# Two of eight FFN chunks convolved on TensorE in 64x64 tiles, in place of one in 128x128

## The chip, the cores and the metric

The kernel runs on one core of one Trainium2 chip. The metric is the time of one execution on the device in microseconds; a kernel's time is the median of its runs. The profile is of one such execution, taken by the hardware profiler. PE is TensorE's matmuls, PEld its weight loads, DVE is VectorE, ACT ScalarE, POOL GpSimd, SP SyncE.

## What is computed

A one-layer language model tower over 8 sequences of 512 tokens, with 256 channels: an embedding chosen by the bracket depth at each token, causal attention with 16 heads, and a quantised feed-forward block with a depthwise convolution. The part that the change touches is the last:

```python
def depthwise_conv1d(x_bcl, w, b):
    y = jax.lax.conv_general_dilated(x_bcl, w, window_strides=(1,), padding=[(1, 1)],
                                     dimension_numbers=('NCH', 'OIH', 'NCH'), feature_group_count=x_bcl.shape[1])
    return y + b[None, :, None]
h = bit_linear(x, w1)                                  # 256 -> 1024 channels
h = depthwise_conv1d(h.transpose(0, 2, 1), conv_w, conv_b)   # three taps along the sequence
h = h.transpose(0, 2, 1)
h = jax.nn.silu(h)
return bit_linear(h, w2)                               # 1024 -> 256 channels
```

`bit_linear` rounds each token's row to 8 bits by the row's largest magnitude, and the weights to -1, 0, 1 times a scale. So the second one can start only when the largest of all 1024 hidden values of a token is known.

## The kernel before

The program is written engine by engine, each engine's instructions in a fixed order, with semaphores between them. After an attention phase of some 104 us comes the FFN, one sequence (here called a batch) after the other. The 1024 hidden channels are 8 chunks of 128 channels on partitions, with 512 tokens along the free dimension, and the stages of up to four batches are interleaved in a loop body called `feed` on every engine (TensorE L582, ScalarE L889, GpSimd L1155, VectorE L1486).

For one batch b the work is this:

- `expand(b, c)` on TensorE (L501): four f16 matmuls of 512 columns put chunk c into PSUM bank c % 4, so chunks c and c + 4 share a bank. An expansion waits until the chunk that was in its bank four expansions ago has been read by all its readers.
- Chunks 0 to 6 are convolved off TensorE. ScalarE writes the middle tap plus bias to `pre` (`middle_tap`, L826). For chunks 2 to 6 ScalarE also writes the left tap to a side buffer (`left_tap`, L817) and GpSimd adds it (`add_side`, L1127); for chunks 0 and 1 (and chunk 6 of the last batch) VectorE adds the left tap (`left_outer`, L1417). VectorE adds the right tap for all seven (`right_outer`, L1423). ScalarE's `silu` (L841) then takes two chunks at a time, and chunk 6 alone.
- Chunk 7 is convolved on TensorE. ScalarE copies it to SBUF (`copy_last`, L835), and `convolve` (L523) runs three f32 matmuls over it with diagonal 128x128 matrices of the three taps (`tap_diag`, filled once by `diagonals`, L1340), the outer ones shifted by one column. The result goes back to bank 3, and `silu_last` (L858) reads it there.
- `find_top` on VectorE (L1433) takes the largest magnitude per token over a partition's chunks, when all silus are done. `turn_top` (L534) transposes it on TensorE, `hidden_scale` (L1442) reduces it, `spread_scale` (L544) spreads the scale, ScalarE copies it (`copy_scale`, L867), and VectorE (`round_hidden`, L1464) and GpSimd (`round_pooled`, L1134) round the hidden values.
- `contract` on TensorE (L560) multiplies with w2, 16 matmuls for each half; `put_o` (L879) copies a half out, and `finish` (L1147) adds the residual.

In `feed(i)` TensorE transposes the maxima of batch i + 1, expands chunks 6 and 7 of batch i + 2, spreads the scale, expands chunk 0 of batch i + 3, convolves chunk 7 of batch i + 2, and expands chunks 1 and 2 of batch i + 3; the half contractions stand around chunks 3 to 5. In the text an expansion or a tap is called by its chunk: left tap 2 is `left_tap(b, 2)`.

Of the kernel before, what the change touches and what calls it, by code (L numbers as in the profile page):

```python
# [14 lines left out]
P = 128  # L15
# [11 lines left out]
VC = HC - 1  # L27
POOL_PAIR = 0
SIDE = (2, 3, 4, 5, 6)
PLAIN = (0, 1)  # L30


def on_side(b, c):

    return c in SIDE and (b, c) != (B - 1, VC - 1)

# [63 lines left out]
def build(nc, x, level_emb, w_attn, w_proj, w1, conv_w, conv_b, w2, cf, ck, out):  # L100
    with ExitStack() as ctx:
# [91 lines left out]
        def pair(r, q):  # L193
# [11 lines left out]
        side += [r2[:, :], marks[:, :, :].rearrange("p g t -> p (g t)").bitcast(F32),  # L205
                 counts[:, :, :].rearrange("p g t -> p (g t)").bitcast(F32)]
# [22 lines left out]
        tap_left = {c: sem(f"tap_left_{c}") for c in PLAIN + (VC - 1,)}  # L229
# [58 lines left out]
        def _(pe):  # L288
# [212 lines left out]
            def expand(b, c):  # L501
# [21 lines left out]
            def convolve(b):  # L523

                pe.wait_ge(s["p_copied"], b + 1)
                if b == 0:
                    pe.wait_ge(s["conv_ready"], 4)
# [54 lines left out]
            def feed(i, par):  # L582
# [4 lines left out]
                if live[2]:  # L587
                    for c in range(3, 6):
                        expand(i + 2, c)
# [15 lines left out]
                if live[3]:  # L605
                    expand(i + 3, 1)
                    expand(i + 3, 2)
# [42 lines left out]
            expand(2, 2)  # L650
# [7 lines left out]
            pe.wait_ge(s["silu_last"], B)  # L658
# [10 lines left out]
        def _(act):  # L669
# [156 lines left out]
            def middle_tap(b, c):  # L826
# [4 lines left out]
                wait(act, silu_ready[(c // 2 + 2) % 4], b + c // 4)  # L831
# [3 lines left out]
            def copy_last(b):  # L835

                act.wait_ge(p_psum[VC], b + 1)
                wait(act, s["conv_psum"], b)
                nc.scalar.activation(p_copy[:, :], bank[VC % 4][:, :], ACT.Copy).then_inc(s["p_copied"], 1)

            def silu(b, r, q):  # L841
# [4 lines left out]
                for c in range(2 * q, min(2 * q + 2, VC)):  # L846
                    act.wait_ge(tap_right[c], b + 1)
                    if on_side(b, c):
                        act.wait_ge(side_added[c], b + 1)
# [5 lines left out]
                n = min(2, VC - 2 * q)  # L855
                nc.scalar.activation(pair(r, q)[:, 0:n, :], pre[:, k:k + n, :], ACT.Silu).then_inc(silu_ready[q], 1)  # L856

            def silu_last(b, r):  # L858

                if b < 2:  # L860
# [3 lines left out]
                nc.scalar.activation(pair(r, HC // 2 - 1)[:, 1, :], bank[VC % 4][:, :], ACT.Silu,  # L864
                                     bias=cb[:, VC:HC]).then_inc(s["silu_last"], 1)
# [23 lines left out]
            def feed(i, par):  # L889
# [24 lines left out]
                if live[3]:  # L914
# [31 lines left out]
            left_tap(0, 6)  # L946
# [5 lines left out]
            copy_last(0)  # L952
            silu(0, 0, 2)
            middle_tap(0, 6)
# [7 lines left out]
            silu(0, 0, 3)  # L962
            silu_last(0, 0)
# [23 lines left out]
            left_tap(1, 6)  # L987
            copy_last(1)
            layer_norm(B - 1, 1)
            middle_tap(1, 6)  # L990
# [6 lines left out]
            silu_last(1, 1)  # L997
            round_up(B - 1, 0)
            silu(1, 1, 3)
# [12 lines left out]
            copy_last(2)  # L1012
            copy_scale(1)
            left_tap(2, 6)
            silu(2, 0, 1)
            middle_tap(2, 6)
# [4 lines left out]
            silu_last(B - 1, 1)  # L1021
            silu(B - 1, 1, 3)
# [9 lines left out]
        def _(pool):  # L1032
# [122 lines left out]
            def feed(i, par):  # L1155

                live = stages(i)
                if live[3]:
                    for c in range(2, 7):
                        if on_side(i + 3, c):  # L1160
                            add_side(i + 3, c)
# [15 lines left out]
            add_side(0, 6)  # L1177
# [11 lines left out]
            add_side(1, 6)  # L1189
            round_pooled(0, 0)  # L1190
            quantise(B - 1)
            for c in range(2, 7):
# [12 lines left out]
        def _(dve):  # L1205
# [217 lines left out]
            def right_outer(b, c):  # L1423
# [4 lines left out]
                elif not on_side(b, c):  # L1428
                    dve.wait_ge(tap_left[c], 1)
# [3 lines left out]
            def find_top(b, r):  # L1433

                for q in range(HC // 2):
                    dve.wait_ge(silu_ready[q], b + 1)
                dve.wait_ge(s["silu_last"], b + 1)
# [48 lines left out]
            def feed(i, par):  # L1486
# [49 lines left out]
            right_outer(0, 6)  # L1536
# [20 lines left out]
            right_outer(1, 6)  # L1557
# [53 lines left out]
```

## Time and profile before

| | us |
|---|---|
| median of three runs | 255.68 |
| their range | 254.3 to 255.7 |
| the profiled execution | 254.88 |
| its span, from the first to the last instruction | 253.1 |

Some 1.8 us of an execution lie outside the span. The span is the time between the first and the last instruction of the program in the trace; a row's start is counted from the beginning of the span. The busy time of an engine is the union of its instructions, without waits and instructions that only set registers or issue transfers; matmuls are pipelined, so their records overlap, and a record lasts longer than the time until the next one can begin. In the chain, each step was released by the one before it.

### The profile page before, as it was taken

How to read it: one execution, taken by the hardware profiler on the slowest of the kernel's cores; microseconds unless marked ns; L12 is line 12 of the kernel's file. 1: busy time of each engine (PE TensorE's matmuls, PEld its weight loads, DVE VectorE, ACT ScalarE, POOL GpSimd, SP SyncE). 2: the span in 40 equal slices, each digit the busy share in tenths (PEclk: the TensorE clock that was granted, in tenths of full speed). 3: DMA queues.
4: the chain of work that ended last, by engine and by line, in shares of the span. 5: the costliest groups of instructions: out<-in, count | busy, mean ns of one | idle time of the engine just before them, and what ended most of it. 6: DMA issues, size and time to landing. Idle time of an engine off the chain costs nothing.

```text
span 253.1 us, 4258 instructions
## 1 busy us (share of the span) xinstructions
PE 234.8 (93%) x1383; PEld 152.7 (60%) x1391; DVE 219.4 (87%) x384; ACT 208.1 (82%) x362; POOL 172.6 (68%) x162
## 2 busy tenths in 40 slices
PE   7988899999999999999999778989899898998984
PEld 4743487777777777478666344555545555464863
DVE  3888889897878787495899899999999999999976
ACT  4665865868687878899999999999999999999720
POOL 5044524588989896797658968768579584877950
PEclk9999999999999999999999999999999999999999
DMA  6900000004040404004012040040202002020144
GB/s 184 383 2 3 1 0 3 1 0 85 0 84 3 84 0 85 0 1 83 3 37 46 3 85 0 0 83 4 83 0 74 13 0 83 3 83 0 36 135 166
DMA packets 22230, 12.26 MB, mean 48 GB/s; under 512 B 17232, under 2 KB 21584, under 8 KB 21952
## 3 DMA queue, kind: packets, MB, share of 16 engines
q1 hardware_dynamic: 22208, 11.99, 17.5%
q8 instruction: 11, 0.18, 0.3%
q14 instruction: 11, 0.09, 0.1%
HBM read 3.60 MB, written 4.19 MB: 31 GB/s over the span
## 4 chain that ended last, share of the span: by engine, by line
PE 38%; DVE 29%; ACT 19%; issue 9%; POOL 2%; DMA 1%; ACTq 0%; DVEq 0%; SPq 0%; another core or an unknown queue 0%
DVE r L1440 11%; PE bank L421 10%; PE bank L518 9%; ACT hid L856 5%; PE bank L398 4%; ACT xn L743 4%; ACT pre L832 4%; PE bank L570 3%; PE bank L541 2%; DVE pre L1420 2%; DVE stats L1300 2%; POOL st L1078 2%; PE bank L419 2%; DVE bank L1268 2%; DVE hid_q L1482 1%
## 5 line engine op out<-in xcount | busy, mean ns | idle before, releaser
L518 PE MATMUL bank<-xs_t,w1t 128*128 128x512 f16 x256 | 60.9, 379 | 1.1 <-ACT hid L864 0.9
L1430 DVE SCALAR_TENSOR_TENSOR pre<-bank,cws,pre 128x511 f32<-128x511 f32 x56 | 39.9, 740 | 4.0 <-ACT pre L832 3.6
L1131 POOL TENSOR_TENSOR pre<-pre,wa 128x511 f32<-128x511 f32 x24 | 30.0, 1273 | 19.5 <-DVE pre L1430 19.5
L832 ACT ACTIVATE pre<-bank,cb,cws 128x512 f32<-128x512 f32 x56 | 42.6, 794 | 0.7
L518 PEld LDWEIGHTS bank<-xs_t,w1t 128*128 128x128 f16 x256 | 24.0, 98 | 30.4 <-issue 4.8
L1071 POOL TENSOR_TENSOR hid<-hid,count 128x1024 f32<-128x1024 f32 x15 | 35.1, 2357 | 7.4 <-ACT hid L721 7.4
L1440 DVE TENSOR_REDUCE r<-hid 128x512 f32<-128x4096 f32 x8 | 35.4, 4419 | 0.3 <-issue 0.3
L398 PEld LDWEIGHTS bank<-v_blk,hid 128*128 128x128 f32 x256 | 31.0, 192 | 4.9 <-DVE y_norm L1288 3.4
L856 ACT ACTIVATE hid<-pre 128x1024 f32<-128x1024 f32 (+1 forms) x32 | 33.7, 1052 | 0.3 <-POOL pre L1131 0.3
L421 PE MATMUL bank<-wp,y_t 128*128 128x256 f32 x128 | 32.0, 380 | 0.0
L398 PE MATMUL bank<-v_blk,hid 128*128 128x68 f32 x256 | 31.4, 274 | 0.5 <-DVE y_norm L1288 0.3
L721 ACT ACTIVATE hid<-bank 128x512 f32<-128x512 f32 x32 | 17.4, 589 | 9.7 <-PE bank L382 9.6
L421 PEld LDWEIGHTS bank<-wp,y_t 128*128 128x128 f32 x128 | 21.9, 191 | 4.6
L1092 POOL TENSOR_SCALAR xq<-xr,st 128x256 f32<-128x256 f32 x32 | 14.9, 480 | 8.1 <-ACT xr L756 7.8
L1268 DVE TENSOR_REDUCE row_max<-bank 128x16 f32<-128x512 f32 x24 | 15.7, 681 | 4.9 <-PE bank L361 4.4
L294 PE MATMUL bank<-ones 128*128 128x256 bf16 x104 | 17.1, 312 | 1.8 <-POOL round_col L1035 1.0
L743 ACT ACTIVATE xn<-h,st 128x256 f32<-128x256 f32 x32 | 17.4, 597 | 1.2 <-POOL st L1080 1.1
L1078 POOL TENSOR_TENSOR st<-st,minus_half 128x4 f32<-128x4 f32 x8 | 8.5, 1068 | 14.0 <-DVE st L1312 14.0
L756 ACT ACTIVATE xr<-xn,round_col,st 128x256 f32<-128x256 f32 x32 | 17.7, 600 | 0.2
L1105 POOL TENSOR_TENSOR x_half<-xq,x_half 128x1024 f16<-128x1024 f32 x8 | 17.1, 2135 | 0.2
L823 ACT ACTIVATE wa<-bank,cws 128x511 f32<-128x511 f32 x24 | 16.7, 695 | 0.1
L570 PE MATMUL bank<-w2t,y_norm 128*128 128x256 f16 x128 | 15.1, 273 | 0.0
(165 smaller groups left out, 494.7 us busy)
## 6 DMA issues: line engine op xcount, KB each, us to landing
out<-h SPq DMA_DIRECT2D x7, 512.0 KB, 2.9
hid<-in_w SPq DMA_DIRECT2D x2, 1024.0 KB, 7.7
wa<-in_w_attn SPq DMA_DIRECT2D x1, 768.0 KB, 4.6
wp<-in_w_proj SPq DMA_DIRECT2D x1, 256.0 KB, 8.9
out<-h SPq DMA_DIRECT2D x1, 256.0 KB, 2.1
out<-h SPq DMA_DIRECT2D x2, 128.0 KB, 2.0
shared<-in_emb SPq DMA_DIRECT2D x1, 128.0 KB, 2.1
r<-in_ck SPq DMA_DIRECT2D x2, 64.0 KB, 2.0
```

The source lines that it names most:

```text
L398: mm = nc.tensor.matmul(bank[4 + t % 2][:, c * w:(c + 1) * w], expo[r][:, c, t * P:(t + 1) * P], v_blk[:, c, :], start=True, stop=True)
L421: mm = nc.tensor.matmul(o, y_t[:, u, t, j, :], wp[:, j, :], start=False, stop=(j == DC - 1))
L518: mm = nc.tensor.matmul(bank[c % 4][:, :], w1t[:, j, c * P:(c + 1) * P], xs_t[:, b, a, :, j, :], start=(j == 0 and a == 0), stop=(j == DC ...
L570: mm = nc.tensor.matmul(o, rounded(r, c, t), w2t[:, c, :], start=(c == 0), stop=(c == HC - 1))
L743: nc.scalar.activation(xn[:, t, 0:D], at(h1, b, t, slice(None)), ACT.Identity, bias=st[:, 6, t:t + 1], scale=st[:, 5, t:t + 1]).then_inc(s ...
L832: nc.scalar.activation(pre[:, c % 4, :], bank[c % 4][:, :], ACT.Identity, bias=cb[:, c:c + 1], scale=cws[:, c, 1:2]).then_inc(tap_mid[c], 1)
L856: nc.scalar.activation(pair(r, q)[:, 0:n, :], pre[:, k:k + n, :], ACT.Silu).then_inc(silu_ready[q], 1)
L1071: nc.gpsimd.tensor_tensor(e, e, count[:, r:r + 1, :].broadcast_to([P, 2, T]), ALU.mult).then_inc(s["weighted"], 1)
L1131: nc.gpsimd.tensor_tensor(pre[:, c % 4, 1:T], pre[:, c % 4, 1:T], side[SIDE.index(c)][:, 1:T], ALU.add).then_inc(side_added[c], 1)
L1268: V.tensor_reduce(maxima(b)[:, t, :], bank[(t + 1) % 2][:, :].rearrange("p (h l) -> p h l", l=L), AX_X, ALU.max).then_inc(s["row_max_ready ...
L1430: V.scalar_tensor_tensor(pre[:, c % 4, 0:T - 1], bank[c % 4][:, 1:T], cws[:, c, 2:3], pre[:, c % 4, 0:T - 1], ALU.mult, ALU.add).then_inc( ...
L1440: V.tensor_reduce(top[:, :], v, AX_XY, ALU.max, apply_absolute_value=True).then_inc(s["top_ready"], 1)
```

## The change

Chunk 6 joins chunk 7 on TensorE (`VC` is now the first such chunk, 6). ScalarE copies both to SBUF, chunk 6 into the space of `marks` (the old side buffer of chunk 6), chunk 7 where it went before. `convolve` no longer uses the whole array for one chunk: a tap's diagonal is cut into two 64x64 halves per chunk, and for each of the three taps four matmuls run, each with 64 rows and 64 columns of the array, at the four positions: row half h of chunk n goes to column half n. Row half 0 of both chunks ends up in bank 2, row half 1 in bank 3, so the channels of the two chunks are interleaved by halves, and w2 and the convolution's bias are permuted in the same way when the inputs are laid out. Two last silus read the two banks.

VectorE drops the right tap of chunk 6 (and its left tap for the last batch), GpSimd its addition, and ScalarE its left tap, its middle tap and its silu. The scale copy stands between the two chunk copies. Expansion 2 moves from the end of `feed` to the group of expansions 3 to 5 of the next one, and waits for the first last silu, as bank 2 now holds a convolved result.

```diff
-VC = HC - 1
+VC = HC - 2
-SIDE = (2, 3, 4, 5, 6)
+SIDE = (2, 3, 4, 5)
...
-        tap_diag = sb("tap_diag", [P, 3, P], F32)
-        p_copy = k_blk[:, :, :, :].rearrange("p c h l -> p (c h l)")
+        tap_diag = sb("tap_diag", [P, 2, 3, 64], F32)
+        p_copy = [marks[:, :, :].rearrange("p g t -> p (g t)").bitcast(F32), k_blk[:, :, :, :].rearrange("p c h l -> p (c h l)")]
...
                 n, before = (c - 4, b) if c >= 4 else (c + 4, b - 1)
-                if n == VC:
-                    wait(pe, s["silu_last"], before + 1)
+                if n >= VC:
+                    wait(pe, s["silu_last"], 2 * before + n - VC + 1)
...
             def convolve(b):
-                pe.wait_ge(s["p_copied"], b + 1)
+                pe.wait_ge(s["p_copied"], 2 * b + 2)
...
-                o = bank[VC % 4]
-                nc.tensor.matmul(o[:, :], tap_diag[:, 1, :], p_copy[:, :], start=True, stop=False)
-                nc.tensor.matmul(o[:, 1:T], tap_diag[:, 0, :], p_copy[:, 0:T - 1], start=False, stop=False)
-                nc.tensor.matmul(o[:, 0:T - 1], tap_diag[:, 2, :], p_copy[:, 1:T],
-                                 start=False, stop=True).then_inc(s["conv_psum"], 1)
+                for k in (1, 0, 2):
+                    o_cols, p_cols = ((1, T), (0, T), (0, T - 1))[k], ((0, T - 1), (0, T), (1, T))[k]
+                    for n in range(2):
+                        for h in range(2):
+                            rows = slice(64 * h, 64 * (h + 1))
+                            mm = nc.tensor.matmul(bank[VC % 4 + h][64 * n:64 * (n + 1), slice(*o_cols)],
+                                                  tap_diag[rows, n, k, :], p_copy[n][rows, slice(*p_cols)],
+                                                  start=(k == 1), stop=(k == 2))
+                mm.then_inc(s["conv_psum"], 1)
...
                 if live[2]:
-                    for c in range(3, 6):
+                    for c in range(2, 6):
                         expand(i + 2, c)
...
                 if live[3]:
                     expand(i + 3, 1)
-                    expand(i + 3, 2)
...
-            def copy_last(b):
+            def copy_chunk(b, n):
-                act.wait_ge(p_psum[VC], b + 1)
+                act.wait_ge(p_psum[VC + n], b + 1)
                 wait(act, s["conv_psum"], b)
-                nc.scalar.activation(p_copy[:, :], bank[VC % 4][:, :], ACT.Copy).then_inc(s["p_copied"], 1)
+                nc.scalar.activation(p_copy[n], bank[VC % 4 + n][:, :], ACT.Copy).then_inc(s["p_copied"], 1)
...
-            def silu_last(b, r):
+            def silu_last(b, r, n):
                 act.wait_ge(s["conv_psum"], b + 1)
-                nc.scalar.activation(pair(r, HC // 2 - 1)[:, 1, :], bank[VC % 4][:, :], ACT.Silu,
-                                     bias=cb[:, VC:HC]).then_inc(s["silu_last"], 1)
+                nc.scalar.activation(pair(r, HC // 2 - 1)[:, n, :], bank[VC % 4 + n][:, :], ACT.Silu,
+                                     bias=cb[:, VC + n:VC + n + 1]).then_inc(s["silu_last"], 1)
...
                 if live[2]:
-                    silu_last(i + 2, par)
+                    silu_last(i + 2, par, 0)
+                    silu_last(i + 2, par, 1)
                 if live[3]:
                     left_tap(i + 3, 2)
-                if live[2]:
-                    silu(i + 2, par, 3)
...
-                    copy_last(i + 3)
+                    copy_chunk(i + 3, 0)
                 if live[2]:
                     copy_scale(i + 2)
                 if live[3]:
+                    copy_chunk(i + 3, 1)
+                if live[3]:
                     silu(i + 3, 1 - par, 1)
-                    if on_side(i + 3, 6):
-                        left_tap(i + 3, 6)
-                    middle_tap(i + 3, 6)
                     silu(i + 3, 1 - par, 2)
...
             def diagonals():
-                for k in range(3):
-                    V.tensor_scalar(tap_diag[:, k, :], ident, cws[:, VC, k:k + 1], None, ALU.mult).then_inc(s["conv_ready"], 1)
+                for h in range(2):
+                    rows = slice(64 * h, 64 * (h + 1))
+                    V.tensor_tensor(tap_diag[rows, :, :, :].rearrange("p n k q -> p (n k) q"),
+                                    ident[rows, 64 * h:64 * (h + 1)].unsqueeze(1).broadcast_to([64, 6, 64]),
+                                    cws[rows, VC:HC, :].rearrange("p n k -> p (n k)").unsqueeze(2).broadcast_to([64, 6, 64]),
+                                    ALU.mult).then_inc(s["conv_ready"], 1)
...
-                if live[2]:
-                    if not on_side(i + 2, 6):
-                        left_outer(i + 2, 6)
-                    right_outer(i + 2, 6)
```

What stands in a row on TensorE around one convolution in the loop, before: from the spreading of the scale (L550) over expansion 0, the convolution (L529 to L531) and expansions 1 and 2 to the contraction (L570). `x4` is one expansion.

```order
L550 MATMUL bank<-cf_sb,ht 128x128 x4
L518 MATMUL bank<-xs_t,w1t 128x512 x4
L529 MATMUL bank<-k_blk,tap_diag 128x512
L530 MATMUL bank<-k_blk,tap_diag 128x511
L531 MATMUL bank<-k_blk,tap_diag 128x511
L518 MATMUL bank<-xs_t,w1t 128x512 x8
L570 MATMUL bank<-w2t,hid_q 128x256 x16
L518 MATMUL bank<-xs_t,w1t 128x512 x12
```

And the same place now; L511 is the expansion, L526 the convolution (`marks` is the copy of chunk 6, `k_blk` of chunk 7), L567 the contraction.

```order
L547 MATMUL bank<-cf_sb,ht 128x128 x4
L511 MATMUL bank<-xs_t,w1t 128x512 x4
L526 MATMUL bank<-marks,tap_diag 64x512 x2
L526 MATMUL bank<-k_blk,tap_diag 64x512 x2
L526 MATMUL bank<-marks,tap_diag 64x511 x2
L526 MATMUL bank<-k_blk,tap_diag 64x511 x2
L526 MATMUL bank<-marks,tap_diag 64x511 x2
L526 MATMUL bank<-k_blk,tap_diag 64x511 x2
L511 MATMUL bank<-xs_t,w1t 128x512 x4
L567 MATMUL bank<-w2t,hid_q 128x256 x16
L511 MATMUL bank<-xs_t,w1t 128x512 x16
```

Twelve matmuls stand where three stood, and one expansion (number 2) has moved from ahead of the contraction to behind it: 8 and 12 matmuls have become 4 and 16.

On ScalarE the place is from middle taps 4 and 5 to left tap 2 of the next batch, before: L839 is the chunk's copy, L871 the scale's, L864 the last silu, L856 a silu.

```order
L832 ACTIVATE pre<-bank,cb,cws 128x512 x2
L839 ACTIVATE k_blk<-bank 128x512
L871 ACTIVATE t_t<-bank 128x512
L856 ACTIVATE hid<-pre 128x2x512
L823 ACTIVATE marks<-bank,cws 128x511
L832 ACTIVATE pre<-bank,cb,cws 128x512
L856 ACTIVATE hid<-pre 128x2x512
L832 ACTIVATE pre<-bank,cb,cws 128x512 x2
L864 ACTIVATE hid<-bank,cb 128x512
L823 ACTIVATE wa<-bank,cws 128x511
L856 ACTIVATE hid<-pre 128x512
L885 ACTIVATE shared<-bank,ht 128x256 x2
```

And now, with L834 for a chunk's copy, L865 for the scale's, L858 for a last silu, L850 for a silu.

```order
L827 ACTIVATE pre<-bank,cb,cws 128x512 x2
L834 ACTIVATE marks<-bank 128x512
L865 ACTIVATE t_t<-bank 128x512
L834 ACTIVATE k_blk<-bank 128x512
L850 ACTIVATE hid<-pre 128x2x512 x2
L827 ACTIVATE pre<-bank,cb,cws 128x512 x2
L858 ACTIVATE hid<-bank,cb 128x512 x2
L818 ACTIVATE wa<-bank,cws 128x511
L879 ACTIVATE shared<-bank,ht 128x256 x2
```

Left tap 6, middle tap 6 and the single silu are gone, a copy stands ahead of the scale's and one behind it, and two last silus stand ahead of left tap 2.

## Rows read from the trace of the kernel before

**Rows 1.** The page: busy us, share of the span, instructions; the clock in 40 slices.

```profile
PE 234.8 (93%) x1383; PEld 152.7 (60%) x1391; DVE 219.4 (87%) x384; ACT 208.1 (82%) x362; POOL 172.6 (68%) x162
...
PEclk9999999999999999999999999999999999999999
```

**Rows 2.** Busy time by stretch, one batch: length, busy by engine (instructions), clock, DMA share, GB/s.

```profile
198.34:213.45 15.11, 14.40 (x78) 8.10 (x78) 14.80 (x17) 14.92 (x26) 10.65 (x7) 1.00 0.10 35
```

**Rows 3.** The chain that ended last, in order of time: start us, us, engine, what.

```profile
122.62 0.86 PE bank L529 x2
...
194.00 4.43 DVE r L1440
...
209.12 4.43 DVE r L1440
...
231.96 1.13 PE bank L529 x2
...
234.80 6.99 PE bank L570 x64
241.81 0.67 PE bank L541 x4
```

**Rows 4.** The timeline of TensorE in that batch: start us, us, engine, line, operation, operands.

```profile
200.87 0.60 PE L550 MATMUL bank<-cf_sb,ht 128*128 128x128 f32 x4
201.49 1.02 PE L518 MATMUL bank<-xs_t,w1t 128*128 128x512 f16 x4
202.35 1.02 PE L529 MATMUL bank<-k_blk,tap_diag 128*128 128x512 f32 x2
...
204.92 1.89 PE L518 MATMUL bank<-xs_t,w1t 128*128 128x512 f16 x8
206.65 1.91 PE L570 MATMUL bank<-w2t,hid_q 128*128 128x256 f16 x16
208.39 2.75 PE L518 MATMUL bank<-xs_t,w1t 128*128 128x512 f16 x12
```

**Rows 5.** The timeline of ScalarE in that batch, up to the next copy.

```profile
201.07 0.60 ACT L839 ACTIVATE k_blk<-bank 128x512 f32<-128x512 f32 x1
201.57 0.59 ACT L871 ACTIVATE t_t<-bank 128x512 f32<-128x512 f32 x1
...
203.65 0.78 ACT L832 ACTIVATE pre<-bank,cb,cws 128x512 f32<-128x512 f32 x1
...
205.62 1.45 ACT L832 ACTIVATE pre<-bank,cb,cws 128x512 f32<-128x512 f32 x2
206.96 0.74 ACT L864 ACTIVATE hid<-bank,cb 128x512 f32<-128x512 f32 x1
207.57 0.68 ACT L823 ACTIVATE wa<-bank,cws 128x511 f32<-128x511 f32 x1
208.13 0.69 ACT L856 ACTIVATE hid<-pre 128x512 f32<-128x512 f32 x1
208.70 0.83 ACT L885 ACTIVATE shared<-bank,ht 128x256 f32<-128x256 f32 x2
...
214.42 1.48 ACT L832 ACTIVATE pre<-bank,cb,cws 128x512 f32<-128x512 f32 x2
```

**Rows 6.** The timeline of VectorE in that batch: right tap 6, left and right taps.

```profile
204.46 0.75 DVE L1430 SCALAR_TENSOR_TENSOR pre<-bank,cws,pre 128x511 f32<-128x511 f32 x1
...
206.43 1.42 DVE L1420 SCALAR_TENSOR_TENSOR pre<-bank,cws,pre 128x511 f32<-128x511 f32 x2
207.77 1.40 DVE L1430 SCALAR_TENSOR_TENSOR pre<-bank,cws,pre 128x511 f32<-128x511 f32 x2
```

**Rows 7.** The timeline of TensorE at the only matmuls with 8 rows.

```profile
10.62 0.60 PE L323 MATMUL bank<-level_rows,group_pick 8*128 8x512 f16 x2
11.15 0.39 PE L294 MATMUL bank<-ones 128*128 128x256 bf16 x2
```

**Rows 8.** The timeline of TensorE at the convolution of batch 1, with its wait.

```profile
141.41 1.13 PE L529 MATMUL bank<-k_blk,tap_diag 128*128 128x512 f32 x2 [1.34 <-ACT k_blk L839]
```

More of the change, by code:

```diff
@@ L228, in build @@
         tap_right = [sem(f"tap_right_{c}") for c in range(VC)]
-        tap_left = {c: sem(f"tap_left_{c}") for c in PLAIN + (VC - 1,)}
+        tap_left = {c: sem(f"tap_left_{c}") for c in PLAIN}
         side_ready = {c: sem(f"side_ready_{c}") for c in SIDE}
@@ L657, in _ @@
             turn_top(B - 1)
-            pe.wait_ge(s["silu_last"], B)
+            pe.wait_ge(s["silu_last"], 2 * B)
             pe.wait_ge(tap_right[4], B)
@@ L830, in middle_tap @@
                 act.wait_ge(p_psum[c], b + 1)
-                wait(act, silu_ready[(c // 2 + 2) % 4], b + c // 4)
+                wait(act, silu_ready[(2, 1, 0)[c // 2]], b + c // 4)
                 nc.scalar.activation(pre[:, c % 4, :], bank[c % 4][:, :], ACT.Identity, bias=cb[:, c:c + 1],
                                      scale=cws[:, c, 1:2]).then_inc(tap_mid[c], 1)
-            def copy_last(b):
-                act.wait_ge(p_psum[VC], b + 1)
+            def copy_chunk(b, n):
+                act.wait_ge(p_psum[VC + n], b + 1)
                 wait(act, s["conv_psum"], b)
-                nc.scalar.activation(p_copy[:, :], bank[VC % 4][:, :], ACT.Copy).then_inc(s["p_copied"], 1)
+                nc.scalar.activation(p_copy[n], bank[VC % 4 + n][:, :], ACT.Copy).then_inc(s["p_copied"], 1)
             def silu(b, r, q):
@@ L845, in silu @@
                     act.wait_ge(s["wq_ready"], 2)
-                for c in range(2 * q, min(2 * q + 2, VC)):
+                for c in (2 * q, 2 * q + 1):
                     act.wait_ge(tap_right[c], b + 1)
-                    if on_side(b, c):
+                    if c in SIDE:
                         act.wait_ge(side_added[c], b + 1)
@@ L854, in silu @@
                 k = 2 * (q % 2)
-                n = min(2, VC - 2 * q)
-                nc.scalar.activation(pair(r, q)[:, 0:n, :], pre[:, k:k + n, :], ACT.Silu).then_inc(silu_ready[q], 1)
-            def silu_last(b, r):
+                nc.scalar.activation(pair(r, q)[:, :, :], pre[:, k:k + 2, :], ACT.Silu).then_inc(silu_ready[q], 1)
+            def silu_last(b, r, n):
                 if b < 2:
@@ L951, in _ @@
             silu(0, 0, 1)
-            copy_last(0)
+            copy_chunk(0, 0)
+            copy_chunk(0, 1)
             silu(0, 0, 2)
-            middle_tap(0, 6)
             middle_tap(1, 0)
@@ L961, in _ @@
             layer_norm(B - 2, 1)
-            silu(0, 0, 3)
-            silu_last(0, 0)
+            silu_last(0, 0, 0)
+            silu_last(0, 0, 1)
             layer_norm(B - 2, 2)
@@ L986, in _ @@
             layer_norm(B - 1, 0)
-            left_tap(1, 6)
-            copy_last(1)
+            copy_chunk(1, 0)
+            copy_chunk(1, 1)
             layer_norm(B - 1, 1)
-            middle_tap(1, 6)
             layer_norm(B - 1, 2)
@@ L996, in _ @@
             scale_up(B - 1)
-            silu_last(1, 1)
+            silu_last(1, 1, 0)
+            silu_last(1, 1, 1)
             round_up(B - 1, 0)
-            silu(1, 1, 3)
             round_up(B - 1, 1)
@@ L1011, in _ @@
             middle_tap(2, 5)
-            copy_last(2)
+            copy_chunk(2, 0)
             copy_scale(1)
-            left_tap(2, 6)
+            copy_chunk(2, 1)
             silu(2, 0, 1)
-            middle_tap(2, 6)
             silu(2, 0, 2)
@@ L1020, in _ @@
                 feed(i, i % 2)
-            silu_last(B - 1, 1)
-            silu(B - 1, 1, 3)
+            silu_last(B - 1, 1, 0)
+            silu_last(B - 1, 1, 1)
             put_o(B - 3, 1, 0)
@@ L1158, in feed @@
                 if live[3]:
-                    for c in range(2, 7):
-                        if on_side(i + 3, c):
-                            add_side(i + 3, c)
+                    for c in SIDE:
+                        add_side(i + 3, c)
                 if i < B - 4:
@@ L1188, in _ @@
             low_part(B - 2)
-            add_side(1, 6)
             round_pooled(0, 0)
             quantise(B - 1)
-            for c in range(2, 7):
+            for c in SIDE:
                 add_side(2, c)
@@ L1433, in find_top @@
             def find_top(b, r):
-                for q in range(HC // 2):
+                for q in range(HC // 2 - 1):
                     dve.wait_ge(silu_ready[q], b + 1)
-                dve.wait_ge(s["silu_last"], b + 1)
+                dve.wait_ge(s["silu_last"], 2 * b + 2)
                 wait(dve, s["top_psum"], b)
@@ L1590, in chunks, with turned @@
         return a.reshape(a.shape[0] // P, P, -1).transpose(1, 0, 2)
+    def turned(a):
+        last = a[VC * P:].reshape(2, 2, 64, -1).transpose(1, 0, 2, 3).reshape(a[VC * P:].shape)
+        return np.concatenate([a[:VC * P], last])
     a = {n: np.asarray(inputs[n]) for n in _INS}
@@ L1599 @@
         "conv_w": chunks(a["L0_ffn_conv_w"]),
-        "conv_b": a["L0_ffn_conv_b"].reshape(HC, P).T,
-        "w2": chunks(a["L0_ffn_w2"].T).reshape(P, -1),
+        "conv_b": turned(a["L0_ffn_conv_b"]).reshape(HC, P).T,
+        "w2": chunks(turned(a["L0_ffn_w2"].T)).reshape(P, -1),
     }
```

14 lines of the change are left out of this document (2 added, 12 removed).

## The prediction, made blind

> **What bounds the kernel now.** I read the page first: TensorE is the busiest engine, at nine tenths, and its clock is granted in full in every slice, so nothing here is a matter of the clock [rows 1]. [...] Then the chain: the reduction find_top begins at 194.00 and again at 209.12, so a batch takes 15.12 us, and four more pairs like this one stand in the chain, up to batch 6 [rows 3]. Last come the timelines of the three engines in that batch, to see which wait would be next [rows 4 to 6].
>
> In that batch TensorE runs the first expansion of the next batch (201.49), the convolution of the last chunk (202.35 to 204.92, so 2.57 us for its three matmuls), two more expansions and a contraction, with no gap between them [rows 4]. On ScalarE middle tap 1 starts at 206.28 (the second of the two from 205.62); VectorE's two left taps, two right taps and find_top stand behind it [rows 3, 5, 6].
>
> **The change part by part.** Each f32 matmul of 512 columns is two records, one behind the other; three of them take 2.57 us, so a pass takes 0.43 [rows 4]. The change makes three matmuls twelve, each still over 512 (or 511) columns in two passes, on four tiles: 24 passes in place of 6. A tile's second pass needs the same part of the array as its first, so it begins 0.43 later. Nothing in the trace has two tiles at work at once, so I bound it: all four together take 6 slots of 0.43, or 2.57 us; none together 24 slots, 10.28. Between the two lies the case in which matmuls begin in the order of the program, as all rows here do: the second pass of a tile waits for its first, the next tile's first pass can begin only with that second one, so passes overlap in pairs, and twelve matmuls take 12 + 1 slots, 5.57 us. I take this, since it needs nothing that the rows do not show.
>
> Going to another tile size and back has a price too. Behind the only matmuls with few rows (8 rows, L323) stands a gap: the two begin at 10.62, and at 0.216 each (eight f16 matmuls of 512 columns in 1.73, 204.92 to 206.65) they have streamed by 11.05; the next one begins at 11.15 [rows 4, 7]. I count that 0.1 on the way in and again on the way out, 0.2 for a convolution, with zero as the lower end. So 5.77 us, 3.2 more than before.
>
> What goes, per batch: one right tap on VectorE (0.75 [rows 6]); on ScalarE one left tap, one middle tap and a half silu (0.68, 0.78, 0.69), against one more copy (0.60) and one more last silu (0.74) [rows 5]; one addition on GpSimd, which is not near its limit [rows 2]. VectorE and ScalarE each get some 0.8 us lighter. None of it shortens the batch, because of what is moved:
>
> - The second copy stands behind the scale copy, and the convolution waits for both. Copy 0 needs an earlier expansion than the old copy and can have its place, 201.07; the scale copy waits for transposes that end at 200.87 + 0.60, so it stays at 201.57; copy 1 runs from 202.06 to 202.66. The convolution begins at 202.70, 0.35 later than now and 1.63 behind the start of copy 0 [rows 4, 5].
> - Expansion 2 is moved behind the contraction and waits for the first last silu, which frees its bank. It ends 0.86 (expansion 1) + 1.74 (contraction, 208.39 - 206.65) + 1.02 (its own four matmuls with their tail) = 3.62 behind the convolution [rows 4]. ScalarE's left tap 2 waits for it and starts 0.05 later. Queued behind left tap 2 are both output copies, three left taps, four middle taps, a silu and then copy 0 of the next convolution. They now reach from 207.57 to 215.79 (the pair from 214.42 ends at 215.90, less 0.11 of overlap), and 0.57 of that is the silu that goes: 7.65 us [rows 5].
>
> That closes a loop: convolution + 3.67 + 7.65 + 1.63 = convolution + 12.95. With 5.77 a batch takes 18.72 in place of 15.12, 3.60 more. The other loop (expansion 1, middle tap 1, left and right taps, find_top) runs from 202.70 + 5.77 = 208.47 over 1.02 for the expansion, 0.84 for the tap and three VectorE steps of 0.67 to 212.34 in place of 209.12, 3.2 more; the first covers it. TensorE's own work, 14.40 + 3.2 = 17.6, and VectorE's 14.05 are below both. No transfer moves: what SP's and GpSimd's queues wait for only comes later.
>
> At the ends: convolution 0 lies on the chain, +3.2 [rows 3]; convolution 1 follows a wait of 1.34 us for its copy, so what is late there passes on, +3.0 with a little slack [rows 8]; the last is on the chain with 6.99 us of contractions and the last transposes straight behind it, +3.2 [rows 3]. The diagonals on VectorE, once, become two products of 384 elements on 64 rows in place of three of 128; beside ScalarE's rounding at 50 us I count nothing, a few tenths if that cover is gone.
>
> Sum: 3.2 + 3.0 + 5 x 3.60 + 3.2 = 27.4. On the profiled execution, 254.88 (of which 253.1 is span), that gives 282.3. That execution stands 0.8 under the median of the runs shown, 255.68; I leave the 0.8 to the range.
>
> **The rivals.** (A) Four tiles at once: nothing holds a tile back but its own passes, 2.57 + 0.2 = 2.77 us. For it: the operands and banks of neighbours are disjoint. Against it: a second pass stands in the program between one tile's first and the next tile's. The loop is then 15.72, 0.60 more over five batches, and 0.2 at each of three ends: 254.9 + 3.6 = 258.5; without the gaps for the tile size 15.52 and 256.9. So even a perfect packing gains nothing here, as the later start and the moved expansion eat what ScalarE and VectorE save. [...]
>
> (B) No overlap at all: 24 slots and the gaps, 10.48 us, 7.9 more; 8 x 7.9 and 5 x 0.4 make 65: 320. For it: no two matmuls of this trace stream together. Against it: neighbours share neither rows nor bank.
>
> (C) Not slower: tile passes on half the rows stream faster than the rows here, and the convolution ends within 2.17 us (15.12 - 12.95, the point from which the loop decides the other way). Then the lighter ScalarE and VectorE show, until TensorE's 14.40 and the waits among the three stop it, some 0.2 to 0.5 a batch below now: about 253. Against it: a pass of 512 columns takes 0.43 in all three of the convolution's lines, and halving the rows leaves the columns as they are.
>
> A weight load that is not hidden belongs to the forecast's own range: were a fifth of a slot exposed before each of the twelve second passes, a convolution would take 1 us more, and all eight 8 to 9.
>
> **How the numbers follow.** Forecast (13 slots) 0.55, A 0.28, B 0.09, C 0.08. The forecast's own range is 279 (no gaps for the tile size, a little slack) to 292 (weights exposed). The whole range of 255 to 292 takes in A and leaves out B, C and a little of the top, together just under 0.2. Faster by over 1% needs C at its best, 0.05; within 1%, which is about what a measurement of this kernel can tell from no change, is nearly half of A and the rest of C, 0.15; slower is the forecast, B and the other half of A, 0.80. The time is that of the forecast, 282.3.
>
> **What would show it.** In the profile after, the starts of the convolution's 24 records tell: in pairs 0.43 apart, with 5.6 to 5.8 from the first to the next expansion (forecast), in fours (A), or each alone (B). The distance between two find_top should be the convolution plus 12.9; ScalarE should stand idle before left tap 2, waiting for expansion 2, and VectorE before left tap 1. A convolution under 3 us would overthrow the forecast, and a batch under 15.1 us the loop.

## The result: 258.73 us, 1.6% slower, and not the 282 of the forecast

The changed kernel takes 258.73 us (median of four runs, 258.63 to 259.02), the kernel before 255.0 on the same chip: a ratio of 1.0155, 95% interval 1.0127 to 1.0184. Slower was foretold, but by 27 us, and it is under 4. The time is that of rival A, 258.5. The profiled execution took 258.74, its span is 256.9, the granted clock was 0.999 on average [rows 1 for before].

The page after, with the busy times and the granted clock in 40 slices:

```profile
PE 235.0 (91%) x1527; PEld 148.7 (58%) x1535; DVE 214.5 (83%) x374; ACT 204.8 (80%) x355; POOL 164.3 (64%) x155
...
PEclk9999999999999999999999999999999999999999
```

VectorE, ScalarE and GpSimd did get lighter, and TensorE's busy time is 0.2 longer although it convolves two chunks in place of one. Four records of its timeline after begin together, and six such groups follow each other (the same columns as in [rows 4]):

```profile
203.31 1.02 PE L511 MATMUL bank<-xs_t,w1t 128*128 128x512 f16 x4 [0.33 <-issue]
204.61 0.65 PE L526 MATMUL bank<-marks,tap_diag 64*64 64x512 f32 x2 [0.27 <-ACT k_blk L834]
204.62 0.65 PE L526 MATMUL bank<-k_blk,tap_diag 64*64 64x512 f32 x2
205.09 0.60 PE L526 MATMUL bank<-marks,tap_diag 64*64 64x512 f32 x2
205.10 0.60 PE L526 MATMUL bank<-k_blk,tap_diag 64*64 64x512 f32 x2
...
206.82 0.60 PE L526 MATMUL bank<-k_blk,tap_diag 64*64 64x511 f32 x2
207.34 1.04 PE L511 MATMUL bank<-xs_t,w1t 128*128 128x512 f16 x4
```

The 24 passes take six slots: 0.48 for the first, 0.43 for each of the others, and 0.11 until the whole-array matmul behind them begins (206.80 + 0.43 = 207.23, and expansion 1 begins at 207.34). That is 2.73 us, against 2.57 for one chunk before [rows 4]. The chain after still has its loop, now 15.69 us long (211.21 - 195.52) where it was 15.12 [rows 3]:

```profile
195.52 4.41 DVE r L1428
...
204.61 2.80 PE bank L526 x24
207.41 0.98 PE bank L511 x4
209.10 1.34 ACT hid L858 x2
211.21 4.41 DVE r L1428
...
235.99 2.80 PE bank L526 x24
238.79 7.10 PE bank L567 x64
```

ScalarE's waits in the FFN loop (from 150 to 235 us; us in total, times, longest) show where the loop closes:

```profile
ACT wa L818 <- PE bank L511: 3.0, 5, 0.6
ACT hid L850 <- POOL pre L1120: 2.2, 5, 0.5
ACT pre L827 <- PE bank L511: 1.4, 5, 0.3
```

The first is left tap 2, which waits 0.6 a batch for the moved expansion 2. The second, silu 2 waiting for GpSimd's addition 5, stands in no step of the prediction. Convolution 1 starts at 141.43 after, against 141.41 before [rows 8], the last at 235.99 against 231.96 [rows 3]. Between the two lie six batches that take 4.01 longer, a little more than the whole 3.86 between the two profiled executions. From convolution to convolution, each against the same batch before, it is 0.71 in the first (16.12 against 15.41), 0.41, 0.54, 0.58 and 0.58 in the next four, and 1.19 in the last (15.69 against 14.50).

### The profile page after: what moved, and what is told of

It reads as the page before. It is cut to its first block, busy times and chain, and to the rows that moved or that the text cites. A ratio compares the mean times of both kernels' runs of the same rounds, so it can differ in the third digit from the quotient of the medians.

```text
span 256.9 us, 4490 instructions
## 1 busy us (share of the span) xinstructions
PE 235.0 (91%) x1527; PEld 148.7 (58%) x1535; DVE 214.5 (83%) x374; ACT 204.8 (80%) x355; POOL 164.3 (64%) x155
## 4 chain that ended last, share of the span: by engine, by line
PE 41%; DVE 24%; ACT 16%; issue 9%; POOL 6%; DMA 1%; SPq 1%; ACTq 0%; DVEq 0%; another core or an unknown queue 0%; POOLq 0%
PE bank L414 10%; PE bank L526 9%; DVE r L1428 9%; PE bank L511 8%; POOL pre L1120 4%; PE bank L391 4%; ACT xn L738 3%; ACT hid L858 3%; PE bank L567 3%; DVE pre L1418 2%; DVE stats L1286 2%; PE bank L412 2%; POOL st L1067 2%; ACT t_t L865 2%; DVE bank L1254 1%
## 5 line engine op out<-in xcount | busy, mean ns | idle before, releaser
L511 PE MATMUL bank<-xs_t,w1t 128*128 128x512 f16 x256 | 60.9, 379 | 3.9 <-issue 1.6
L511 PEld LDWEIGHTS bank<-xs_t,w1t 128*128 128x128 f16 x256 | 23.5, 98 | 34.6 <-issue 8.1
L827 ACT ACTIVATE pre<-bank,cb,cws 128x512 f32<-128x512 f32 x48 | 37.0, 799 | 2.1 <-PE bank L511 1.4
L1418 DVE SCALAR_TENSOR_TENSOR pre<-bank,cws,pre 128x511 f32<-128x511 f32 x48 | 34.1, 744 | 4.2 <-ACT pre L827 4.0
L850 ACT ACTIVATE hid<-pre 128x1024 f32<-128x1024 f32 x24 | 28.9, 1206 | 3.0 <-POOL pre L1120 3.0
L526 PE MATMUL bank<-marks,tap_diag 64*64 64x511 f32 (+1 forms) x96 | 22.3, 597 | 4.2 <-ACT k_blk L834 4.2
L526 PE MATMUL bank<-k_blk,tap_diag 64*64 64x511 f32 (+1 forms) x96 | 22.3, 597 | 0.0
L1410 DVE SCALAR_TENSOR_TENSOR pre<-bank,cws,pre 128x511 f32<-128x511 f32 x16 | 12.0, 749 | 8.4 <-ACT pre L827 8.3
```

The lines of the kernel that those rows point to most:

```text
L511: mm = nc.tensor.matmul(bank[c % 4][:, :], w1t[:, j, c * P:(c + 1) * P], xs_t[:, b, a, :, j, :], start=(j == 0 and a == 0), stop=(j == DC ...
L526: mm = nc.tensor.matmul(bank[VC % 4 + h][64 * n:64 * (n + 1), slice(*o_cols)], tap_diag[rows, n, k, :], p_copy[n][rows, slice(*p_cols)], s ...
L827: nc.scalar.activation(pre[:, c % 4, :], bank[c % 4][:, :], ACT.Identity, bias=cb[:, c:c + 1], scale=cws[:, c, 1:2]).then_inc(tap_mid[c], 1)
L850: nc.scalar.activation(pair(r, q)[:, :, :], pre[:, k:k + 2, :], ACT.Silu).then_inc(silu_ready[q], 1)
L1418: V.scalar_tensor_tensor(pre[:, c % 4, 0:T - 1], bank[c % 4][:, 1:T], cws[:, c, 2:3], pre[:, c % 4, 0:T - 1], ALU.mult, ALU.add).then_inc( ...
```

## The experiments

The theory after the result: four tiles stream together, and the loss is the loop "convolution + 12.95", made of the second copy's place and expansion 2's. Rivals: the loop through find_top, the scale's transposes and the scale copy, along which the chain after runs; silu 2's wait; the convolution's length alone. In the diffs a line without a sign only shows the place, and `...` stands for lines left out. Behind each time stands the 95% interval of its ratio to the kernel before; "a batch" with a number is the distance of two find_top in the loop.

**The copies.** In the first three runs ScalarE's `feed` is edited (and, where the chunk copies move, those of batch 2, ahead of the loop, too).

```diff
                     copy_chunk(i + 3, 0)
+                    copy_chunk(i + 3, 1)
                 if live[2]:
                     copy_scale(i + 2)
                 if live[3]:
-                    copy_chunk(i + 3, 1)
```

> Undone: ScalarE's two chunk copies stand together again, ahead of the scale copy. Theory (the batch is the loop 'convolution + 12.95', in which the scale copy between the copies costs 0.47): the convolution starts 0.47 earlier in its loop, two find_top stand 15.2 apart in place of 15.69, and the time falls by 2.3 to 2.8, to about 256.2. Rival (the batch is the loop through find_top, the transposes and the scale copy, as the chain of waits has it): the scale copy comes 0.47 later and takes VectorE's rounding and find_top with it, so the batch gets no shorter, 258.7 to 261.

256.38 us (1.0053 to 1.0086 of the kernel before), a batch of 15.35. The theory's side, though 0.34 came out and not 0.47. The timeline of this run shows why (TensorE, then VectorE's right taps 4 and 5):

```profile
201.12 0.60 PE L547 MATMUL bank<-cf_sb,ht 128*128 128x128 f32 x4
202.05 1.02 PE L511 MATMUL bank<-xs_t,w1t 128*128 128x512 f16 x4 [0.33 <-issue]
203.00 0.65 PE L526 MATMUL bank<-marks,tap_diag 64*64 64x512 f32 x2
```

```profile
201.20 1.42 DVE L1417 SCALAR_TENSOR_TENSOR pre<-bank,cws,pre 128x511 f32<-128x511 f32 x2 [0.20 <-ACT pre L827]
```

The convolution now follows expansion 0 with no wait for a copy: that expansion is last. It starts 0.33 behind the scale's transposes, and its bank is the one that right tap 4 reads: that tap waited 0.20 for middle tap 4 and takes some 0.75 of this row, up to 201.95.

```diff
-                if live[3]:
-                    left_tap(i + 3, 2)
                 if live[0]:
                     put_o(i, par, 0)
                 if live[3]:
+                    left_tap(i + 3, 2)
                     left_tap(i + 3, 3)
```

> As the run before, and ScalarE's copy of the first output half stands ahead of left tap 2, so that it fills the 0.60 in which ScalarE waits for expansion 2. Theory: the loop loses another 0.6 until something else is last; TensorE stood idle 0.27 ahead of the convolution and 0.3 to 0.35 at two other places, so a batch of 15.0 to 15.2 and 254.5 to 256.0. Rival (silu 2's wait for GpSimd's last addition, 0.5 a batch, is what ScalarE really lacks): that wait stays at 0.5 and the time stays within 0.4 of the run before.

With both edits 255.24 (1.0011 to 1.0044), a batch of 15.12: the theory's side. But silu 2's wait grew from 0.4 to 0.7 a batch (2.2 in five, 4.3 in six), so the rival's wait is the next bound, at the length that a batch had in the kernel before.

> Only the copy of the first output half ahead of left tap 2; the scale copy stays between the two chunk copies. Theory: of the 0.6 only some 0.3 a batch comes out, as the scale copy then waits for the transposes of the scale (they end at 202.98, it begins at 203.39) and holds up copy 1: a batch of 15.4, 257.2. Rival (the two gains add up with no interaction): 15.1 a batch and 255.7.

256.52 (1.0053 to 1.0115), a batch of 15.25: better than the theory's 15.4. Of the 0.6 a batch 0.44 came out; the other 0.16 is now a wait of left tap 3. Alone the two edits are worth 0.34 and 0.44 a batch, together 0.57, so they overlap. (In the profiled execution of this run the granted clock stands at 8 tenths in two slices near its start; the batches lie behind them.)

**The length of the convolution.** Two runs make it longer without touching the rest of the order.

```diff
-                for k in (1, 0, 2):
...
-                    for n in range(2):
-                        for h in range(2):
+                for n in range(2):
+                    for k in (1, 0, 2):
...
+                        mm = nc.tensor.matmul(bank[VC % 4 + n][:, slice(*o_cols)],
+                                              tap_diag[n][:, k, :], p_copy[n][:, slice(*p_cols)],
```

> The change without the packing: both chunks convolved by three whole 128x128 matmuls each, one after the other, with the rest of the change as it is (the channels stay in their order, and the second chunk's diagonals are filled later, into a buffer of the attention phase). Twelve passes of 0.43 are 5.15, which is close to the 5.57 that the forecast gave the packed version. Theory: the loop has no slack, so a batch takes 5.15 + 12.95 = 18.1, and with 2.4 to 2.6 for each of the three convolutions outside the loop 276 to 279. Rival (the loop has slack that a longer convolution uses up first, so that the forecast's batch was mis-sized too): under 272.

278.22 (1.0907 to 1.0947), a batch of 18.19, the theory's. Its convolution, on TensorE's timeline, lasts 203.58 - 198.33 = 5.25:

```profile
198.33 2.84 PE L524 MATMUL bank<-marks,tap_diag 128*128 128x512 f32 x6 [0.28 <-ACT k_blk L832]
201.01 2.73 PE L524 MATMUL bank<-k_blk,absent 128*128 128x512 f32 x6
203.58 1.03 PE L511 MATMUL bank<-xs_t,w1t 128*128 128x512 f16 x4
```

So the packing does halve the work (2.73 for 5.25), and it is what keeps the moved chunk from costing 19 us more.

```diff
-                for k in (1, 0, 2):
-                    o_cols, p_cols = ((1, T), (0, T), (0, T - 1))[k], ((0, T - 1), (0, T), (1, T))[k]
-                    for n in range(2):
-                        for h in range(2):
-                            rows = slice(64 * h, 64 * (h + 1))
+                for n in range(2):
+                    for h in range(2):
+                        rows = slice(64 * h, 64 * (h + 1))
+                        for k in (1, 0, 2):
+                            o_cols, p_cols = ((1, T), (0, T), (0, T - 1))[k], ((0, T - 1), (0, T), (1, T))[k]
```

> The change with its twelve convolution matmuls in another order, all three taps of a tile in a row and then the next tile, so that a tile's first pass stands behind six passes of the one before. If a pass starts as soon as its quarter of the array is free, whatever stands ahead of it: six slots still, 2.8 for a convolution and 258.7. If TensorE starts strictly in the order of the program (the rule of the forecast): 24 passes less the 3 that can start beside another tile's last, 21 slots, 9.0 for a convolution, 6.2 more for each of eight, some 308. If it looks past a few waiting matmuls and no further: between the two, and the starts of the 24 records show how far.

282.01 (1.106 to 1.1165; four runs from 280.47 to 285.09), a batch of 18.42: between the two ends, and by chance nearly the time of the forecast. TensorE's timeline of one such convolution (a tile's first pass has 0.64 or more, the later ones 0.59; marks is chunk 6, so tiles 1 and 2, k_blk chunk 7, tiles 3 and 4):

```profile
218.16 2.41 PE L526 MATMUL bank<-marks,tap_diag 64*64 64x512 f32 x8 [0.28 <-ACT k_blk L834]
219.99 0.64 PE L526 MATMUL bank<-k_blk,tap_diag 64*64 64x512 f32 x1
...
220.90 0.65 PE L526 MATMUL bank<-k_blk,tap_diag 64*64 64x511 f32 x2
...
221.33 2.36 PE L526 MATMUL bank<-k_blk,tap_diag 64*64 64x511 f32 x8
223.62 0.60 PE L511 MATMUL bank<-xs_t,w1t 128*128 128x512 f16 x2
```

Tile 3 begins 1.83 behind tile 1, tile 4 (in the pair at 220.90) 0.91 behind tile 3: each tile begins together with the third pass of the tile before, when that one has three passes left. Twelve slots, 5.46 us up to the next expansion. This left two readings, and another order tells them apart:

```diff
-                for k in (1, 0, 2):
...
+                for n, h, k in [(n, h, k) for ks in ((1, 0), (2,)) for n in range(2) for h in range(2) for k in ks]:
```

> The change with the first two taps of each tile in a row (four passes of a tile, then four of the next), and the third taps of all four tiles behind them. It tells apart two readings of the run with three taps of a tile in a row, where a tile's first pass began together with the third pass of the tile before. Reading 1 (TensorE sets passes aside for each tile by itself, up to three waiting behind the one at work, and goes on down the program until a pass finds its tile's three places taken): all four tiles start together, six slots, 2.73 for a convolution and 258.7. Reading 2 (one window over all tiles, past which it does not look, of three or four waiting passes): the second tile starts at once, the third one slot later and the fourth two, eight slots or more, 3.5 to 3.9 and 264 to 267.

259.02 (1.0155 to 1.0188), a batch of 15.72, and all four tiles begin together again:

```profile
204.79 0.65 PE L524 MATMUL bank<-marks,tap_diag 64*64 64x512 f32 x2 [0.28 <-ACT k_blk L832]
204.82 0.65 PE L524 MATMUL bank<-k_blk,tap_diag 64*64 64x512 f32 x2
205.27 0.60 PE L524 MATMUL bank<-marks,tap_diag 64*64 64x512 f32 x2
```

The fourth tile's first pass stands here behind nine waiting passes of the other tiles, and starts within 0.05 of the first tile's. Reading 2 is out; reading 1, up to three waiting passes for each tile, fits all 24 starts of the three orders. That it is three places and not another mechanism that comes out the same is read from these orders alone.

The shorter convolution:

```diff
-                for k in (1, 0, 2):
+                for k in (1,):
...
-                                                  start=(k == 1), stop=(k == 2))
+                                                  start=True, stop=True)
```

> Leaves out the outer two taps of chunks 6 and 7, so a convolution has two slots in place of six, about 1.0 us. Theory (two loops, and VectorE's and TensorE's own work behind them): 'convolution + 12.95' would be 13.95, so it no longer binds; the loop through find_top and the scale copy does, at 14.8 to 15.0 a batch, and the time is 252 to 254. Rival (what is lost by the change is the convolution's length and nothing else): the batch goes on falling with it to 13.95, 1.7 us for each of eight, 245.

255.68 (1.0001 to 1.0054), a batch of 15.18. Both expectations missed, the rival's by far. The convolution takes 1.02 and a batch is still no shorter than before the change. Its chain over one batch:

```profile
194.76 4.41 DVE r L1428
199.17 0.67 DVE pre L1418
...
199.97 0.56 POOL pre L1120
...
203.74 1.30 POOL pre L1120
...
205.22 1.18 ACT hid L850
```

From here the chain goes over the last silus to find_top, but those end at 209.16 and find_top starts at 209.94. What it stands directly behind is VectorE's two left and two right taps, the first of which waits for middle tap 0 (VectorE's timeline):

```profile
207.29 1.42 DVE L1410 SCALAR_TENSOR_TENSOR pre<-bank,cws,pre 128x511 f32<-128x511 f32 x2 [0.55 <-ACT pre L827]
208.63 1.40 DVE L1418 SCALAR_TENSOR_TENSOR pre<-bank,cws,pre 128x511 f32<-128x511 f32 x2
209.94 4.41 DVE L1428 TENSOR_REDUCE r<-hid 128x512 f32<-128x4096 f32 x1
```

So a batch is find_top, right tap 2 behind it on VectorE, four additions on GpSimd (199.97 to 205.04), silu 2, then middle tap 0 of the next batch, whose buffer is that of chunk 4 and so waits for silu 2, the four taps, and find_top: 4.41 + 0.80 + 5.07 + 0.18 + 1.26 + 0.81 + 2.65 = 15.18, from start to start. GpSimd is busy 9.4 of 15 us there, and its four additions in a row still bind. Part of the missed time is something else. Early in the FFN phase TensorE, with less to do, stands idle for 3.15 us, and the sixteen matmuls behind that take 5.31 where the same four expansions take 3.63 later on; the granted clock of these 25 us is 0.93 on average, against 1.00 in the 15 us behind them (TensorE's timeline, then busy time by stretch):

```profile
145.96 5.31 PE L511 MATMUL bank<-xs_t,w1t 128*128 128x512 f16 x16 [3.15 <-ACT hid L858]
193.42 3.63 PE L511 MATMUL bank<-xs_t,w1t 128*128 128x512 f16 x16 [1.03 <-ACT hid L858]
```

```profile
140.00:165.00 25.00, 18.68 (x102) 8.85 (x103) 21.02 (x24) 21.62 (x36) 18.88 (x17) 0.93 0.11 22
165.00:180.00 15.00, 13.00 (x81) 6.92 (x80) 14.03 (x16) 13.94 (x24) 9.44 (x6) 1.00 0.29 71
```

That lies ahead of the batches above, so the 15.18 is not due to it.

**What else can be had.** The next run adds to the second an edit of TensorE's `feed`; its control makes the same one in the kernel before.

```diff
                     expand(i + 3, 0)
+                    expand(i + 3, 1)
                 if live[2]:
                     convolve(i + 2)
-                if live[3]:
-                    expand(i + 3, 1)
```

> As the run with the output copy first (batch 15.12), and TensorE runs expansion 1 ahead of the convolution. Theory: find_top is reached through expansion 1, the middle tap and two left and two right taps, which no longer wait for the convolution; a batch gets 0.1 to 0.25 shorter until TensorE, which then has hardly a gap, is the bound near 14.9; 254.0 to 254.9, level with the kernel before. Rival (the convolution starts up to 0.87 later and what hangs on it, the contraction, expansion 2 and left tap 2, is what counts): a batch of 15.3 or more and 256 to 258.

> A control: the kernel before, unchanged but for expansion 1 ahead of the convolution. Theory: there VectorE, at 14.80 of 15.11, leaves no more than 0.3 a batch, and its convolution waits 0.87 longer; 254.0 to 255.0, no difference above 0.3%. Rival (the order alone is worth what the run with the expansion first gains): 0.5% or more faster, under 253.6.

254.97 (1.0007 to 1.0039), a batch still of 15.12, and not the theory's 14.9 or less. The profile's chain now runs over TensorE (find_top, transposes, expansions 6 and 7, the scale's transposes, two expansions, convolution) and the last silus, but those end at 208.20 and do not hold find_top at 208.99. What holds it is again GpSimd's additions (ScalarE's and VectorE's timelines):

```profile
204.24 1.20 ACT L849 ACTIVATE hid<-pre 128x1024 f32<-128x1024 f32 x1 [0.81 <-POOL pre L1117]
205.53 1.45 ACT L826 ACTIVATE pre<-bank,cb,cws 128x512 f32<-128x512 f32 x2
206.34 1.42 DVE L1407 SCALAR_TENSOR_TENSOR pre<-bank,cws,pre 128x511 f32<-128x511 f32 x2 [0.44 <-ACT pre L826]
```

Silu 2 waits 0.81 for the fourth addition; the middle taps, VectorE's four taps and find_top follow without a gap. The control: 254.62 (0.9988 to 1.0013), no difference, as expected.

Last, VectorE's freed time is spent on GpSimd's loop (the batches outside `feed` are edited in the same way):

```diff
-SIDE = (2, 3, 4, 5)
-PLAIN = (0, 1)
+SIDE = (2, 3, 4)
+PLAIN = (0, 1, 5)
...
+                    left_outer(i + 2, 5)
                     right_outer(i + 2, 5)
...
-                    left_tap(i + 3, 5)
```

> The run with the expansion first, and chunk 5's left tap goes from ScalarE and GpSimd to VectorE (as for chunks 0 and 1), which has room since right tap 6 went. Theory (the last bound in that run is TensorE's chain from find_top over transposes, expansions 6 and 7, the scale's transposes, two expansions and the convolution): the chain is the same, so 15.0 to 15.1 a batch and 254.3 to 255.0. Rival (silu 2's wait for GpSimd's four additions, 0.8 in that run, holds the batch): one addition of 1.27 less, 14.8 or below, and 252.5 to 253.8, faster than the kernel before.

> As the run before, but with expansion 1 behind the convolution again (the run with the output copy first, plus chunk 5's left tap on VectorE). Theory: in the run with the output copy first two loops were level at 15.12, the one through GpSimd's additions and silu 2, and the one through the convolution, expansion 1, the middle tap and VectorE's four taps; without the first the second stays: 15.0 to 15.15 and 254.5 to 255.2. Rival (only GpSimd's loop bound that run): 14.8 or below, 252.5 to 253.8.

254.13 (0.9973 to 0.9996) with a batch of 14.97, and 253.92 (0.9968 to 0.9990) with one of 15.04. Neither comes near the rivals' 14.8, so no loop was alone. In the first, silu 2 waits no more for GpSimd and the batch is 0.15 shorter than with four additions, so its premise, that TensorE's chain alone bound the run with the expansion first, was wrong; VectorE, with one more tap, is now busy 14.78 of 14.97, so next to nothing is left there. Its time lies between the two ranges, close below the theory's. The second is the best of all, 0.2% faster than the kernel before; its time is 0.6 below what was expected. Its last convolution starts at 231.03 (232.56 in the run with the output copy first): 0.86 of this is there at convolution 2, 0.24 comes in the four batches behind it and 0.43 in the last. Its batch by stretch, to be set against [rows 2] (the batch starts at 193.25, so the stretch leaves out 0.08 of it):

```profile
193.33:208.28 14.95, 14.58 (x97) 7.64 (x96) 14.66 (x17) 13.65 (x23) 8.21 (x5) 1.00 0.11 37
```

## Why the prediction missed, step by step

- **The step that failed** is the count of slots: "the second pass of a tile waits for its first, the next tile's first pass can begin only with that second one, so passes overlap in pairs, and twelve matmuls take 12 + 1 slots, 5.57 us". Measured: 6 slots, 2.73 us, which is 6 x 0.43 and 0.16 more. The premise, that matmuls begin in the order of the program "as all rows here do", was drawn from rows in which neighbours share the array; there order and occupancy can't be told apart. In the runs with other orders a tile's passes wait aside, up to three of them, while TensorE begins another tile's (with two taps in a row three of each of three tiles, with the four starts within 0.05 us; tile by tile the next one 0.91 behind, when three are left). The price of that step was 3.00 a convolution; eight times that is 24.0, and the forecast missed by 23.6. The small rest lies in the ends, below, and in the 0.16 where the forecast had 0.2.
- **The loop** stands. Convolution + 12.95 held at four lengths: 2.73 gives 15.68 (measured 15.69), 2.76 gives 15.71 (15.72), 5.25 gives 18.20 (18.19), 5.46 gives 18.41 (18.42). Its three parts hold too, each within 0.1: in the changed kernel left tap 2 starts 3.69 behind the convolution's end (207.34 to 211.03; forecast 3.67), copy 0 7.56 behind left tap 2 (218.59; 7.65), the next convolution 1.71 behind copy 0 (220.30; 1.63). Left tap 2 waits 0.6 for expansion 2, and VectorE 0.3 ahead of left tap 1, both as foretold. Had the convolution taken 5.5 us, the time would have been near the forecast's: the tile-by-tile run is that kernel.
- **Rival A** had the mechanism, for this order of the matmuls, and nearly the size: 258.5 for 258.7. That the time is so close is in part luck, as its ends show below. Where it had 0.2 for the tile size, the trace has 0.16: the first slot is 0.05 longer than the others, and the next expansion begins 0.11 behind the last one, where in the kernel before it followed with no gap (204.92). That the 0.05 comes from the tile size isn't shown: behind a wait for its copy a whole-array convolution starts more slowly too, with 0.96 for its first two passes at 141.41 in the kernel before against 0.86 at 202.35. Four tiles at once is what the trace has: four records begin within 0.02, and the slots behind the first, 0.43, are those of one tile. A start in the order of the program is not: in the changed kernel a third tile's first pass starts at 204.62 though second passes that stand ahead of it start at 205.09, and in the run with two taps in a row it starts at 204.82 though whole matmuls that stand ahead of it start at 205.70. The forecast leaned on the wrong one of the two.
- **Rival C** was mis-sized. Its point, a convolution under 2.17, is where the loop would stop to bind, but the "0.2 to 0.5 a batch below now" behind it isn't there: at 1.02 a batch takes 15.18, through GpSimd's additions. GpSimd was left out as "not near its limit" [rows 2]; its busy share said so, its place in a chain didn't.
- **The other loops** are covered by little. With two edits a batch is 15.12, where it was before the change, held by GpSimd's additions; with one addition less it is 15.04 through the loop that the prediction had second (expansion 1, middle tap 1, VectorE's taps, find_top: middle tap 1 waits 1.00 for expansion 1 there), and 14.97 where VectorE is nearly full. So what ScalarE and VectorE save could not show: these loops stand side by side.
- **The ends** were counted at 0.2 each beside five batches of 0.60, 3.6 in all (for A). Measured is nothing up to convolution 1, then 0.71 in the first of six batches, 0.41 to 0.58 in the next four, and 1.19 in the last, where the kernel before had a shorter batch, 14.50, and the changed one has its usual 15.69. The total fits better than its parts.

## What to carry to other kernels

When two parts of an estimate both rest on "nothing in the trace shows it", one order of instructions in a small run decides between a factor of one and two; a rule read from rows without the new case says nothing about it. Let neighbouring matmuls in the program go to different tiles, a tap of all four before the next tap: the same twelve matmuls took 2.73 us so, 2.76 with two taps of a tile in a row, and 5.46 tile by tile. And work taken off busy engines is worth what the second longest loop leaves: list all loops within a few per cent, those through an engine that is idle a third of the time too, before moving work out of one.

## What the runs showed of the hardware

- In the changed kernel, where the four matmuls of one tap stand together, the passes on four 64x64 tiles begin within 0.02 us of each other (204.61 and 204.62), and the 12 f32 matmuls of 511 or 512 columns take 2.73 us (204.61 to 207.34). In the run with three whole 128x128 matmuls for each chunk, the six that do the same take 5.25 (198.33 to 203.58).
- In the run with two taps in a row TensorE began the fourth tile's first pass ahead of nine waiting passes, three of each other tile, with the four starts within 0.05 us (204.79 and 204.82). In the tile-by-tile run, where five more passes of tile 3 stood next in the program, tile 4 began 0.91 behind it (219.99 to 220.90), when three of them were left to wait.
- In the changed kernel an f32 weight load of 64 columns took 129 to 133 ns. In the convolution at 204.61 four loads begin at 205.09 and 205.10, together with the four passes of the second slot; the slots behind the first are 0.42 to 0.43, the first is 0.48, and a whole-array pass of the kernel before took 0.43.
